# Four shared PSUM banks in turn for transposes and projections in an attention kernel

## The edit

The four banks that were `ps_qk`, `ps_vr` and two `ps_pt` become one tensor `ps_ev` of four banks, used in turn. The step's order becomes: transposes 0 to 3, each followed by one q/k projection (banks 0, 1, 2, 3, 0, 1, 2, 3), then v/residual group 0 (bank 0), weighing, and v/residual groups 1 to 3 (banks 1 to 3). ScalarE follows the same order. The waits for free banks are rewritten to match. At the start, the q and k weights are loaded, cast and split ahead of those of v and residual, the first x is prepared in two halves, the first body's v/residual groups 1 to 3 come after its scores, and the identity is only awaited at the first transposes. At the end, body N-2 puts its outputs into `ps_ev`, body N-1 its transposes into the four banks of `ps_so`, and the last body's weighing, normalization, relu and store go by halves.

```diff
-        ps_qk, ps_vr = banks("ps_qk"), banks("ps_vr")
-        ps_pt = [banks(f"ps_pt{n}") for n in range(2)]
-
-        w_loaded = sem("w_loaded")
+
+
+        ps_ev = banks("ps_ev", GROUPS)
...
+        def transposed_at(i, a):
+
+            return bank(ps_so, a) if is_body(i, N - 1) else bank(ps_ev, a * 2 % GROUPS)
+
+        def outputs_at(i):
+
+            return ps_ev if is_body(i, N - 2) else ps_so
...
+            def project_qk(i, n, q):
+                g, m = q // 2, q % 2
+                if is_body(i, 0):
+                    pe.wait_ge(x0_lo, g + 1)
+                else:
+                    pe.wait_ge(xlo_ready, i)
+                if q >= 2:
+                    pe.wait_ge(qk_ready, upto(i, q - 2))
+                elif not is_body(i, 0):
+                    pe.wait_ge(vr_ready, upto(i - 1, q * 2 + 1))
                 tok = slice(g * QTOK, (g + 1) * QTOK)
-                nc.tensor.matmul(ps_qk[:, :], w_hi[:, m, :], x_hi[n % PAIR][:, tok], start=True, stop=False)
-                nc.tensor.matmul(ps_qk[:, :], w_lo[:, m, :], x_hi[n % PAIR][:, tok], start=False, stop=False)
-                nc.tensor.matmul(ps_qk[:, :], w_hi[:, m, :], x_lo[n % PAIR][:, tok], start=False,
+                ps = bank(ps_ev, (q * 2 + 1) % GROUPS)
+                nc.tensor.matmul(ps, w_hi[:, m, :], x_hi[n % PAIR][:, tok], start=True, stop=False)
+                nc.tensor.matmul(ps, w_lo[:, m, :], x_hi[n % PAIR][:, tok], start=False, stop=False)
+                nc.tensor.matmul(ps, w_hi[:, m, :], x_lo[n % PAIR][:, tok], start=False,
                                  stop=True).then_inc(qk_done, 1)
...
             def project_vr(i, n, a):
-                if a > 0 or has(i - 1):
-                    pe.wait_ge(vr_ready, upto(i, a) - 1)
+                if is_body(i, 0):
+                    pe.wait_ge(wlo_ready, 2)
+                if a % 2:
+                    pe.wait_ge(qk_ready, upto(i, 2 + a // 2))
+                elif is_body(i, 1):
+                    pe.wait_ge(vr_ready, a + 1)
+                elif not is_body(i, 0):
+                    pe.wait_ge(pt_ready, upto(i - 2, 2 + a // 2))
                 w_vr_hi = w_hi[:, 2:4, :].rearrange("p w c -> p (w c)")
                 w_vr_lo = w_lo[:, 2:4, :].rearrange("p w c -> p (w c)")
                 for t in range(HALF):
-                    ps = ps_vr[:, t * 2 * COLS:(t + 1) * 2 * COLS]
+                    ps = bank(ps_ev, a)[:, t * 2 * COLS:(t + 1) * 2 * COLS]
...
             def transpose_shifted(i, n, a):
-                if a >= 2 or has(i - 1):
-                    pe.wait_ge(pt_ready, upto(i, a) - 2)
+                if is_body(i, 0) and a == 0:
+                    pe.wait_ge(ident_ready, 1)
+                if not is_body(i, N - 1):
+                    if a < 2:
+                        pe.wait_ge(vr_ready, upto(i + 1, a * 2))
+                    else:
+                        pe.wait_ge(pt_ready, upto(i, a - 2))
                 for t in range(HALF):
                     for p in range(PAIRS):
                         c = t * PAIRS + p
                         pair = shifted[n % 2][:, a * HALF + t, p * 2:p * 2 + 2, :].rearrange("q j f -> q (j f)")
-                        last = nc.tensor.transpose(ps_pt[a % 2][:, c * P:(c + 1) * P], pair, ident[:, :])
+                        last = nc.tensor.transpose(transposed_at(i, a)[:, c * P:(c + 1) * P], pair, ident[:, :])
...
             def weigh_values(i, n):
                 for a in range(GROUPS):
+                    if is_body(i, N - 1):
+                        pe.wait_ge(pt_ready, upto(i, a))
                     for t in range(HALF):
                         for p in range(PAIRS):
                             for s in range(SEQS):
                                 at = a * BANK + (t * PAIRS + p) * 2 * VW
                                 last = nc.tensor.matmul(
-                                    ps_so[s * F:(s + 1) * F, at:at + 2 * VW],
+                                    outputs_at(i)[s * F:(s + 1) * F, at:at + 2 * VW],
                                     probs_t[:, a, t * PAIRS + p, s * F:(s + 1) * F],
                                     v_diag[n % 2][:, s, a, t, p].rearrange("k j d -> k (j d)"), start=True, stop=True)
+                    if is_body(i, N - 1) and a == 1:
+                        last.then_inc(o_half, 1)
...
                     pe.wait_ge(shifted_ready, N)
-                    pe.wait_ge(attn_ready, i - 1)
-                if has(i - 1):
-                    transpose_shifted(i - 1, n + 1, 0)
-                if has(i + 1):
-                    project_qk(i + 1, n + 1, 0, 0)
-                if has(i - 1):
-                    transpose_shifted(i - 1, n + 1, 1)
+                if is_body(i, 0):
+                    for a in range(1, GROUPS):
+                        project_vr(0, 0, a)
+                for a in range(GROUPS):
+                    if has(i - 1):
+                        transpose_shifted(i - 1, n + 1, a)
+                    if has(i + 1):
+                        project_qk(i + 1, n + 1, a)
                 if has(i + 1):
                     project_vr(i + 1, n + 1, 0)
                 if has(i - 1):
-                    transpose_shifted(i - 1, n + 1, 2)
-                if has(i + 1):
-                    project_qk(i + 1, n + 1, 0, 1)
-                if has(i - 1):
-                    transpose_shifted(i - 1, n + 1, 3)
-                if has(i + 1):
-                    project_vr(i + 1, n + 1, 1)
-                    project_qk(i + 1, n + 1, 1, 0)
-                if has(i - 1):
                     pe.wait_ge(v_moved, (i - 1) * 8 + 8)
+                    if has(i + 1):
+                        pe.wait_ge(shifted_ready, i + 1)
                     if has(i):
-                        pe.wait_ge(shifted_ready, i + 1)
-                    pe.wait_ge(pt_ready, upto(i - 1, 3))
+                        pe.wait_ge(pt_ready, upto(i - 1, 3))
                     weigh_values(i - 1, n + 1)
                 if has(i + 1):
-                    project_vr(i + 1, n + 1, 2)
-                    project_qk(i + 1, n + 1, 1, 1)
-                    project_vr(i + 1, n + 1, 3)
-
-            pe.wait_ge(ident_ready, 1)
+                    for a in range(1, GROUPS):
+                        project_vr(i + 1, n + 1, a)
+
             pe.wait_ge(wlo_ready, 1)
-            for a in range(GROUPS):
-                project_qk(0, 0, a // 2, a % 2)
-                project_vr(0, 0, a)
+            for q in range(GROUPS):
+                project_qk(0, 0, q)
+            project_vr(0, 0, 0)
             run_looped(pe, step)
 
         @block.scalar
         def _(act):
-            def copy_qk(i, m, g):
-                act.wait_ge(qk_done, upto(i, m * 2 + g))
+            def copy_qk(i, q):
+                g, m = q // 2, q % 2
+                act.wait_ge(qk_done, upto(i, q))
                 if has(i - 1):
                     act.wait_ge(s_done, i)
-                nc.scalar.copy(qk[:, m, g * QTOK:(g + 1) * QTOK], ps_qk[:, :]).then_inc(qk_ready, 1)
+                nc.scalar.copy(qk[:, m, g * QTOK:(g + 1) * QTOK], bank(ps_ev, (q * 2 + 1) % GROUPS)).then_inc(qk_ready, 1)
 
...
+            def clip_half(i, n, b):
+                tiles = y[:, n % 2, b * TILES // 2:(b + 1) * TILES // 2].rearrange("k t c -> k (t c)")
+                act.wait_ge(sum_ready, halves(i, b))
+                nc.scalar.activation(tiles, tiles, ACT.Relu).then_inc(y_half, 1)
...
+            act.wait_ge(wqk_loaded, 32)
+            nc.scalar.copy(w_hi[:, 0:2, :], w_raw[:, 0:2, :]).then_inc(whi_ready, 1)
+            act.wait_ge(wvr_loaded, 64)
+            nc.scalar.copy(w_hi[:, 2:4, :], w_raw[:, 2:4, :]).then_inc(whi_ready, 1)
...
+            def first_x(a):
+                tok = slice(a * QTOK, (a + 1) * QTOK)
+                nc.vector.transpose(x_t[:, tok], x_in[:, 0, tok]).then_inc(x0_t, 1)
+                dve.wait_ge(x0_t, a + 1)
+                nc.vector.tensor_copy(x_hi[0][:, tok], x_t[:, tok]).then_inc(x0_hi, 1)
+                dve.wait_ge(x0_hi, a + 1)
+                nc.vector.tensor_tensor(x_lo[0][:, tok], x_t[:, tok], x_hi[0][:, tok].bitcast(F32),
+                                        ALU.subtract).then_inc(x0_lo, 1)
...
             def normalize(i, n):
-                heads = ps_so[:, :].rearrange("q (a c) -> q a c", c=BANK)[:, :, 0:HALF * HEADS * VW]
+                heads = outputs_at(i)[:, :].rearrange("q (a c) -> q a c", c=BANK)[:, :, 0:HALF * HEADS * VW]
...
+            def normalize_half(i, n, b):
+                groups = slice(b * GROUPS // 2, (b + 1) * GROUPS // 2)
+                heads = ps_so[:, :].rearrange("q (a c) -> q a c", c=BANK)[:, groups, 0:HALF * HEADS * VW]
+                heads = heads.rearrange("q a (m d) -> q a m d", d=VW)
+                inv = inv_sum[:, :, :].rearrange("q (a t) h -> q a (t h)", t=HALF)[:, groups]
+                if b == 0:
+                    dve.wait_ge(o_half, 1)
+                    dve.wait_ge(attn_ready, i)
```

(128 more changed lines are left out.)

## The program it belongs to

```python
# x (2048, 64, 128); each W (128, 128)
q, k, v = (split_heads(einsum('bfe,ed->bfd', x, W)) for W in (W_query, W_key, W_value))
attn = softmax(einsum('hbqd,hbkd->hbqk', q, k), axis=-1)
out = einsum('hbqk,hbkd->hbqd', attn, v)          # heads joined again
return relu(out + einsum('bfe,ed->bfd', x, W_res))
```

## Where the time went without the edit

| | before |
|---|---|
| median of 3 runs | 1511.38 us (1509.67 to 1512.12) |
| profiled execution | 1508.5 us, span 1506.7 us |
| TensorE busy | 1479.3 us (98%), granted clock 0.997 |
| VectorE / ScalarE / GpSimd busy | 1172.0 / 995.0 / 864.0 us |
| one body in mid-run, scores at 709.75 to scores at 721.26 us | 11.51 us |
| idle time of the v/residual weight load that ScalarE's copy ended | 51.4 us in 126 cases |
| maximum and subtraction on VectorE | 2.29 us each |
| first x on VectorE (transpose, high part, low part) | 1.24, 0.85, 1.23 us, from 8.34 us |
| weights cast on ScalarE | at 7.08 us, after the DMA of the last weight |

### One profiled run, no edit

How to read it: one execution, slowest core, us unless ns; L and a number is a source line. 1 busy time by engine, 2 the same in 40 slices (tenths; PEclk the granted TensorE clock), 3 DMA queues, 4 the chain that set the end, 5 groups by cost and what they waited for, 6 DMA issues and landing times.

```text
span 1506.7 us, 71156 instructions
## 1 busy us (share of the span) xinstructions
PE 1479.3 (98%) x31232; PEld 1287.8 (85%) x31232; DVE 1172.0 (78%) x897; ACT 995.0 (66%) x1666; POOL 864.0 (57%) x1292
## 2 busy tenths in 40 slices
PE   6999999999999999999999999999999999999996
PEld 5888888888888888888888888888888888888885
DVE  5778877877787788778787877887787878778873
ACT  4666666666666666666666666666666666666664
POOL 4566556556655665565566556655655665566554
PEclk9999999999999999999999999999999999999998
DMA  4444444445444444444454444444444544444432
GB/s 77 81 103 84 84 97 98 84 87 102 90 84 93 103 84 84 97 98 84 87 102 90 84 92 104 84 84 96 99 84 86 102 91 84 91 104 84 84 80 61
DMA packets 667041, 135.14 MB, mean 90 GB/s; under 512 B 535648, under 2 KB 666976, under 8 KB 666976
## 3 DMA queue, kind: packets, MB, share of 16 engines
q1 hardware_dynamic: 665600, 134.26, 43.4%
q10 hardware_dynamic: 1376, 0.26, 0.1%
HBM read 67.37 MB, written 67.11 MB: 89 GB/s over the span
## 4 chain that ended last, share of the span: by engine, by line
PE 98%; issue 1%; POOL 1%; DVE 0%; POOLq 0%; ACT 0%
PE ps_so L248 17%; PE ps_pt L239 16%; PE ps_so L228 13%; PE ps_vr L217 12%; PE ps_qk L204 8%; PE ps_vr L218 8%; PE ps_vr L219 8%; PE ps_qk L205 8%; PE ps_qk L206 8%; POOL vr L184 0%; POOL v_diag L187 0%; POOL y L152 0%; DVE row_max L388 0%; POOLq L41 0%; ACT y L319 0%
## 5 line engine op out<-in xcount | busy, mean ns | idle before, releaser
L167 POOL COPY v_diag<-vr 64x264 f32<-64x264 f32 x1024 | 553.2, 540 | 614.7 <-PE ps_so L248 535.6
L313 ACT COPY vr<-ps_vr 128x512 f32<-128x512 f32 x512 | 301.6, 589 | 241.0 <-PE ps_vr L219 223.3
L326 ACT ACTIVATE probs_t<-ps_pt 128x512 f32<-128x512 f32 x512 | 308.1, 603 | 200.3 <-PE ps_pt L239 200.3
L388 DVE TENSOR_REDUCE row_max<-ps_so 128x32 f32<-128x2048 f32 x128 | 293.4, 2292 | 175.8 <-PE ps_so L228 175.8
L306 ACT COPY qk<-ps_qk 128x512 f32<-128x512 f32 x512 | 300.4, 587 | 55.6 <-PE ps_qk L206 11.5
L217 PE MATMUL ps_vr<-w_hi,x_hi 128*128 128x256 f32 x1024 | 335.8, 328 | 0.0
L239 PE MATMUL ps_pt<-ident,shifted 128*128 128x128 f32 x2048 | 313.6, 276 | 2.4 <-issue 1.9
L152 POOL TENSOR_TENSOR y<-attn,vr 128x512 f32<-128x512 f32 x256 | 298.7, 1188 | 22.5 <-issue 7.6
L393 DVE TENSOR_TENSOR shifted<-ps_so,row_max 128x2048 f32<-128x2048 f32 x128 | 293.4, 2292 | 4.4
L248 PEld LDWEIGHTS ps_so<-v_diag,probs_t 128*64 128x64 f32 x8192 | 251.5, 137 | 49.2 <-issue 49.2
L218 PE MATMUL ps_vr<-w_lo,x_hi 128*128 128x256 f32 x1024 | 288.5, 282 | 0.0
(11 more groups left out here) (20 smaller groups left out, 1049.1 us busy)
## 6 DMA issues: line engine op xcount, KB each, us to landing
x_in<-in_r_x_dram SPq DMA_DIRECT2D x512, 128.0 KB, 2.8
out_dram<-y SPq DMA_DIRECT2D x128, 512.0 KB, 3.9
w_raw<-in_L_rec_W_query_dram ACTq DMA_DIRECT2D x1, 64.0 KB, 2.3
w_raw<-in_L_rec_W_key_dram ACTq DMA_DIRECT2D x1, 64.0 KB, 3.2
w_raw<-in_L_rec_W_value_dram ACTq DMA_DIRECT2D x2, 32.0 KB, 3.3
w_raw<-in_L_rec_W_res_dram ACTq DMA_DIRECT2D x2, 32.0 KB, 3.3
```

What stands on the lines that cost most here:

```text
L167: nc.gpsimd.tensor_copy(v_diag[n % 2][j * F:(j + 1) * F, seq, groups, :, :, j].rearrange("k a t p d -> k (a t p) d"), vr[n][seq * F:(seq + ...
L313: nc.scalar.copy(vr[n][:, :, a, :, :, 0:D], ps_vr[:, :].rearrange("k (t j p d) -> k j t p d", t=HALF, j=4, p=PAIRS)).then_inc(vr_ready, 1)
L326: nc.scalar.activation(probs_t[:, a].rearrange("p c q -> p (c q)"), ps_pt[a % 2][:, :], ACT.Exp).then_inc(pt_ready, 1)
```

## A guess before measuring

TensorE, busy 98% of the span, was taken as the limit, so only its own gaps could be won. 1511.4 - 30 (loop) - 4 (start) - 8 (end) = 1469 us, range 1460 to 1484.

## On the chip

The kernel now needs 3.1% less time.

| | before | after |
|---|---|---|
| median | 1511.64 us (1509.67 to 1512.12, 4 runs) | 1464.16 us (1463.82 to 1464.57, 4 runs) |
| ratio | | 0.9688, 95% interval 0.9672 to 0.9705 |
| profiled execution, span | 1508.5 us, 1506.7 us | 1463.85 us, 1462.0 us |
| TensorE busy | 1479.3 us (98%) | 1445.5 us (99%) |
| weight-load idle ahead of L217 / L260 | 61.0 us | 14.3 us |

The kernel became 47.5 us faster by the medians and 44.7 us by the spans of the two profiled executions; the one of before lay 3 us under its median.

A forecast was written before the change was run, and what follows sets the result against it.

The forecast's parts named there:

- one wait per body for a bank: Steady loop: last v/residual projection waits for ScalarE's copy of the one before; removing it gains 0.24 x 126 = 30 us.
- no other wait would replace it: Steady loop: with four banks in turn, each write comes two or more operations after the read freeing its bank.
- spacing of starts: Third q/k matmul to second v/residual matmul: 0.59 us against 0.35 free, so TensorE loses 0.24 us per body.
- The fear: Steady loop: eight ScalarE evictions, 5.6 us, overrun 5.3 us before weighing; 38 us lost, about 1537 us; slower 0.04.
- first matmul at 8 to 10 us, a gain of 4 us: Start: no identity wait until 12.85 us, q/k weights split first, x by halves; 4 us gained.
- two waits, 2.3 and 1.8 us: End: weighing waits 2.34 us for VectorE, last transposes 1.75 us more; free banks remove both, within the 8 us.
- a slowed weighing: End: weighing runs slowed after its wait for VectorE to leave the score bank; no separate size, within the 8 us.
- halves added: End: normalizing, adding and clipping by halves; no separate size, counted with the free banks in 8 us.
- the sum of 8 us: End: gain taken for freed waits, weighing begun by groups, and normalizing, adding and clipping by halves together.

## Looking back

### Why the prediction was right, and where it was off

**The main cause: one wait per body for a bank.** The forecast was that the last v/residual projection of each body loses 0.24 us to ScalarE's copy of the one before it in the single bank, 30 us over 126 bodies, and that bank rotation removes it. The two traces give 30.6 us for those bodies (1451.04 to 1420.44 us), with a body going from 11.51 to 11.27 us. With the old order kept and only that one projection put on another free bank, the kernel took 1484.45 us against 1511.3 us for the kernel before, and a body took 11.30 us. With the new order kept and that projection put on its neighbour's bank, the kernel took 1584.14 us in one run, and a body 12.21 us. So the free bank makes the gain, 26.5 us by itself. The new order adds about 0.03 us per body, 4 us in all: 0.02 us ahead of the weighing and 0.01 us behind it, where the scores no longer wait for the copy of a late q/k projection. That no other wait would replace it held for the new order; in the old one this wait of the scores took its place in small.

The Trainium skill, page "Perfetto Trace Analysis", section "Matmuls", says that independent groups of matmuls should go round different PSUM banks, so that the copying out of one overlaps the matmuls of the next. This case's traces agree: 26.5 us for one projection in eight moved to another bank, over 126 bodies.

**Why the loss was read rightly.** The profile put 0.41 us of idle time per body down to the weight load. Most of that lay under a running matmul. The forecast counted spacing of starts, 0.59 us where unhindered neighbours show 0.35, so 0.24 us. After, that spacing is 0.36 us; in the old order with the bank moved it is 0.34 us.

**What did not happen.** The fear was that eight copies and exponentials in a row on ScalarE would hold TensorE back: if each took 0.70 us, they would not fit into the 5.3 us between the scores and the weighing. In the timeline of ScalarE after, they go in step with TensorE:

```profile
702.59 0.60 ACT L375 ACTIVATE probs_t<-ps_ev 128x512 f32<-128x512 f32 x1 [1.52 <-PE ps_ev L287]
703.28 0.59 ACT L350 COPY qk<-ps_ev 128x512 f32<-128x512 f32 x1
703.76 0.61 ACT L375 ACTIVATE probs_t<-ps_ev 128x512 f32<-128x512 f32 x1
704.41 0.59 ACT L350 COPY qk<-ps_ev 128x512 f32<-128x512 f32 x1
704.90 0.60 ACT L375 ACTIVATE probs_t<-ps_ev 128x512 f32<-128x512 f32 x1
...
706.03 0.61 ACT L375 ACTIVATE probs_t<-ps_ev 128x512 f32<-128x512 f32 x1
```

A pair of exponential and copy takes 1.13 to 1.17 us, the time in which TensorE makes the next pair (1.13 us), and an exponential starts 0.48 us after the copy ahead of it, so a copy doesn't hold the next for its whole 0.59 us. From the start of the scores to the start of the weighing it is 6.91 us against 6.93 before.

**The start was undersized.** The step "first matmul at 8 to 10 us, a gain of 4 us" held for the first matmul: 8.54 instead of 12.85 us, 4.3 us. But the stretch to the second body's scores gained 6.1 us. With the identity made last again (behind the fills of whole buffers) and awaited, and all else as after, the kernel took 1468.66 us against 1464.16, its first matmul came 4.3 us later and its second body's scores 4.55 us later. This price holds with the early x of the new kernel: in the kernel before x was ready only at 11.73 us, so moving the identity alone would have gained at most 1.1 us by that row, an estimate. The rest is 1.6 us; the forecast counted only the first matmul and had no term for it. From the same first matmul at 12.85 us, TensorE ran its first projections at half speed for 6.1 us before and for 4.0 us with the identity made last (below); 2.1 us more at half speed cost about 1 us, an estimate from these two stretches. How much of it the change may claim is open: in two executions with the same start code the half speed lasted 3.3 and 4.8 us, and the second body's scores came at 23.97 and 24.57 us. So some of the 6.1 us is luck: the same start came 0.6 us later in the other execution.

**The end came out at 8.0 us, as taken, but for partly other reasons.** The forecast named two waits, 2.3 and 1.8 us, and a slowed weighing as what free banks would remove, with halves added. With the old banks put back in the last two bodies, both waits returned and the kernel took 1468.59 us; its end was only 3.1 us longer than after. The weighing stayed at 2.10 us, so the bank wait by itself doesn't bring the slowness of before (3.32 us). The free banks let the last weighing start 3.9 us sooner after the last scores (8.71 instead of 12.64 us), but the stretch behind its start is 0.8 us longer (8.89 instead of 8.09 us), with GpSimd adding the residual without a pause. The other 4.8 us, from the kernel before to this run, are by the traces 1.2 us of faster weighing, 0.8 us from weighing the last body by groups, and 2.8 us behind the start of the last weighing (10.90 to 8.09 us), where the last body goes by halves. Groups and halves were not run by themselves. So the sum of 8 us came out although the banks were worth less than the two waits, which is partly luck.

**The total.** The forecast was 1469 us, the time 1464.2. Of the 5 us, 2 are the start, 0.6 the loop, and 2.5 lie between medians and profiled executions, as the profiled execution before lay 3 us under its median. No trace shows these, but they go with the granted clock of the runs: the kernel before took 1509.1 us in a run at 0.997 and 1511.3 to 1512.0 us in runs at 0.994 and 0.995, while all four runs of after had 0.999. The kernel with one bank moved, which keeps the old end, spread the same way (1481.7 us at 0.997, 1486.0 us at 0.995). In which stretch those runs were slow is not shown; the one profiled was slow at its end.

### What to carry to other kernels

When the limiting engine shows one short wait per loop turn that a buffer's reader ends, price it by the spacing of instruction starts and not by the idle time of the weight load, then multiply by the turns: 0.24 us came to 30 us. Moving one writer to a buffer that is free at that moment may take most of the gain without reordering: one projection moved to another bank gave 26.5 of 30.6 us here. A new order that puts writers of one buffer side by side needs the free buffers first, since a reuse right behind the writer cost 0.93 us here instead of 0.24. And a wait that is freed is worth what the next limit leaves of it: 3.9 us came out as 3.1 at the end.

### What the runs showed of the hardware that was not expected

TensorE's first projections run at half speed, and for how long differs between kernels, and between executions of one start. In the kernel before, q/k matmuls of 512 columns follow each other by 0.43 us from 12.85 us on, and by 0.23 us only from about 19 us on; after, the spacing falls between 11.2 and 12.2 us, some 3 us behind the first matmul; with the identity made last in the new kernel, 4.0 us behind it (12.85 to 16.85). In the new kernel with the old banks at the end, whose start is that of after, it falls only at 13.36 us, 4.8 us behind the first matmul, and the second body's scores come 0.60 us later. The column of the granted clock says 1.00 in these stretches, yet the spacing is that of the lower of the two levels. In the traces the records of the clock begin only where the spacing falls (at 11.83 us after, 13.35 with the old banks at the end, 16.83 with the identity last, 19.01 before), so the 1.00 ahead of them is no measurement:

```profile
9.10 0.63 PE L242 MATMUL ps_ev<-x_hi,w_lo 128*128 128x512 f32 x1
9.53 0.63 PE L243 MATMUL ps_ev<-x_lo,w_hi 128*128 128x512 f32 x1
9.95 0.63 PE L241 MATMUL ps_ev<-x_hi,w_hi 128*128 128x512 f32 x1
...
12.51 0.40 PE L242 MATMUL ps_ev<-x_hi,w_lo 128*128 128x512 f32 x1
12.74 0.40 PE L243 MATMUL ps_ev<-x_lo,w_hi 128*128 128x512 f32 x1
```

(Timeline of the start of after.) The start of the new kernel with the old banks at the end:

```profile
12.51 0.63 PE L241 MATMUL ps_ev<-x_hi,w_hi 128*128 128x512 f32 x1
12.94 0.59 PE L242 MATMUL ps_ev<-x_hi,w_lo 128*128 128x512 f32 x1
13.36 0.40 PE L243 MATMUL ps_ev<-x_lo,w_hi 128*128 128x512 f32 x1
...
24.57 1.59 PE L271 MATMUL ps_so<-qk 32*64 32x64 f32 x128
```

The Trainium skill, page "TensorE: Matmul & The Clock Gate", section "Wait — 56ns, not 53.3ns?", gives 426.7 ns for 512 columns at 1.2 GHz and 215.7 ns at 2.4 GHz; the 0.43 us here agree, and the 0.23 us are a little above.

At the end the clock does not follow the wait in front. The weighing of the last body but one took 3.32 us before, at a granted clock of 0.61 in that stretch, behind a wait of 2.34 us. With one bank moved, the same weighing behind the same wait took 2.10 us at a granted clock of 1.00, and the last one 3.79 us at 0.50; with the old banks at the end of the new kernel, both took 2.10 us:

```profile
1460.95 2.10 PE L250 MATMUL ps_so<-v_diag,probs_t 128*64 128x66 f32 x64 [2.34 <-DVE shifted L395]
...
1468.83 3.79 PE L250 MATMUL ps_so<-v_diag,probs_t 128*64 128x66 f32 x64 [0.78 <-ACT probs_t L328]
```

(Timeline of the end of the old kernel with one bank moved.) What decides it stays open; one to two microseconds at the end of such a kernel can't be told ahead from its waits.
